# Two layers of attention and routed experts on one core: the router's last steps moved, and four values loaded at a time

## What was changed

The last two batches get a routing of their own each (batch 6 with two token tiles, batch 7 with two). Batch 7's router parts come one to three steps earlier, the first row index one step later. The last attention outputs are kept one step earlier and projected ahead of the step's `Y`. On VectorE the routing work of the late steps stands ahead of the expert tile's operations. `place` reads `run` and `cnt` in another order. In odd steps ScalarE does its latent and logit copies ahead of the second head's exponentials. Tile and expert numbers are loaded up to four at a time.

```diff
 NF = sum(NS)
 GROUPS = [(4 * g, min(4 * g + 4, NS[0])) for g in range(5)] + [(NS[0] + 4 * g, min(NS[0] + 4 * g + 4, NF)) for g in range(3)]
 NG = len(GROUPS)
+FIRST_OF = {a: g for g, (a, b) in enumerate(GROUPS)}
 GROUP_OF = {n: g for g, (a, b) in enumerate(GROUPS) for n in range(a, b)}
 
 BACK = ((0, 4), (4, 8), (8, 12), (12, 14), (14, 16))
...
 BIG = 3.0e38
 MASKED = 1.0e30
 
-ROUTED = {1: (0, 4), 3: (4, 8), 5: (8, 12), 7: (12, 16)}
-ROUTE_NO = {1: 0, 3: 1, 5: 2, 7: 3}
+ROUTED = {1: (0, 4), 3: (4, 8), 5: (8, 12), 6: (12, 14), 7: (14, 16)}
+ROUTE_NO = {b: r for r, b in enumerate(ROUTED)}
 NR = len(ROUTED)
 VALUES = {0: (0, 0), 1: (0, 1), 2: (0, 2), 4: (0, 3)}
 for _b in range(1, NB):
...
 FILLS = [16 * len(b) for b in BLOCKS]
 D_W = 5 + 2 * NE
 LAST = {NU + 1: (0, 1, 2, 3), NU + 2: (4, 5), NU + 4: (6, 7)}
+LAST_KEEP = NU + 3
 
 
 
...
 PRE = {"a": -7, "a2": -5, "b": -4, "c": -3}
 PRE_0 = {"a": -6, "a2": -4, "b": -3, "c": -2}
 
-LAST_POST = {"sums": 69, "a": 70, "b": 71, "c": 72, "lg": 73, "d": 75, "place": 75}
+LAST_POST = {"sums": 68, "a": 69, "b": 70, "c": 70, "lg": 71, "d": 71, "place": 72}
 POST = {"a": 14, "b": 15, "c": 16, "lg": 16, "d": 18, "place": 18}
 GATES = (15, 25)
-INDEX = {60: (0, 0), 61: (0, 1), 76: (1, 0), 77: (1, 1), 78: (1, 2)}
+INDEX = {60: (0, 0), 62: (0, 1), 73: (1, 0), 74: (1, 1), 75: (1, 2)}
 
 WE = 512 + 128 + 4
 
...
     wq3 = t["w_qkv"].rearrange("(d c h) x -> c d h x", c=3, h=16)
     ysv = [d.rearrange("(s p) d -> p s d", p=128) for d in ys_dram]
 
+    def load(engine, values, a, b, most):
+
+        return nc.values_load_multi_w_load_instructions(
+            values[0:1, a:b], engines={engine}, min_val=0, max_val=most,
+            skip_runtime_bounds_check_because="the index bounds it: experts by a minimum, rows by the chunk's size")[1]
+
 
 
     bank_of = {}
...
             for _ in range(2):
                 if to_send and s <= NU and (s % 2 == 0 or s > 56):
                     send()
+            if (b := post_at(s, "place")) is not None and b in ROUTED:
+                to_send.extend((j, ROUTE_NO[b], b) for j in range(*ROUTED[b]))
+                while to_send and b >= NB - 2:
+                    send()
             if 0 <= n - 2 < NF:
                 back(n - 2)
-            if (b := post_at(s, "place")) is not None and b in ROUTED:
-                to_send.extend((j, ROUTE_NO[b], b) for j in range(*ROUTED[b]))
-                while to_send and b == NB - 1:
-                    send()
 
         return step
 
...
         return ps[5] if n < 18 else ps[0]
 
     def pe_steps(st):
+        experts = [None] * 4
         causal = st == 1
         U0, B0 = NU * st, NB * st
         kH, kL = (a_lth, a_ltl) if st else (a_xth, a_xtl)
...
             t0, t1 = ROUTED[b]
             n8 = 8 * (t1 - t0)
             r = NR * st + ROUTE_NO[b]
-            PX = spare(("cnt", r), a_cnt, r + 1)
+            PX = spare(("cnt", r), a_cnt, r + 1, 3 if b == NB - 2 else None)
             pe.wait_ge(v_hot, r + 1)
             if r == 0:
                 pe.wait_ge(p_set, k["tri"])
...
             i.then_inc(t_fh, 1)
 
         def Y(n):
-            e = pe.value_load(f_ei[0:1, n:n + 1], min_val=0, max_val=NE - 1)
+            if n in FIRST_OF:
+                experts[0:4] = load(mybir.EngineType.PE, f_ei, *GROUPS[FIRST_OF[n]], NE - 1)
+            e = experts[n - GROUPS[GROUP_OF[n]][0]]
             pe.wait_ge(a_fr, NF * st + n + 1)
             if n:
                 pe.wait_ge(v_fy, NF * st + (n if y_bank(n) is y_bank(n - 1) else n - 1))
...
             if s % 2 and 5 <= s < NU + 4:
                 PV(s - 5)
                 PV(s - 4)
-            if s == LAST_POST["d"]:
-                post_d(NB - 1)
+            if s in LAST:
+                out_last(*LAST[s])
+            if s == LAST_POST["b"]:
+                post_b(NB - 1)
             if 2 <= n < NF + 2:
                 Y(n - 2)
-            if s in LAST:
-                out_last(*LAST[s])
             for g in range(NG):
                 if n == max(GROUPS[g][0] - 2, -1):
                     XT(g)
...
 
         def after(s):
 
-            if (b := post_at(s, "b")) is not None:
+            if (b := post_at(s, "b")) is not None and b < NB - 1:
                 post_b(b)
             if (b := post_at(s, "c")) is not None:
                 post_c(b)
-            if (b := post_at(s, "d")) is not None and b in ROUTED and b < NB - 1:
+            if (b := post_at(s, "d")) is not None and b in ROUTED:
                 post_d(b)
             if st == 0:
                 extra(s)
...
             n = s - F0
             if NU < s < NU + 2:
                 expo(s - 2)
-            if s % 2 == 0 and 6 <= s < NU + 5:
+            if s % 2 == 0 and 6 <= s < LAST_KEEP:
                 keep(s - 6)
             if 0 <= s < NU:
                 T(s)
             if s % 2 and 3 <= s < NU:
+                if st and (b := pre_at(s, "c", st)) is not None:
+                    pre_c(b)
+                after(s)
                 expo(s - 3, (1,))
             if s in VALUES:
                 values(*VALUES[s])
             if (b := pre_at(s, "b", st)) is not None:
                 pre_b(b)
-            if st and (b := pre_at(s, "c", st)) is not None:
-                pre_c(b)
-            if s < NU:
-                after(s)
+            if not (s % 2 and 3 <= s < NU):
+                if st and (b := pre_at(s, "c", st)) is not None:
+                    pre_c(b)
+                if s < NU:
+                    after(s)
             if 4 <= s < NU + 4:
                 TR(s - 4)
             if 2 <= s <= NU:
...
                 out(b)
             if 0 <= n < NF:
                 relu(n)
+            if s == LAST_KEEP:
+                keep(NU - 2)
             for g in range(NG):
                 if n == max(GROUPS[g][0] - 2, -1):
                     XT(g)
...
     def place(t0, t1, r):
         n = t1 - t0
         c = cnt[:, 0:16 * n].rearrange("p (a t e) -> p a t e", a=2, e=NE)
+        V(dve.tensor_copy(bas[:, 0, :], run[:, :]))
         dve.wait_ge(a_cnt, r + 1)
-        V(dve.tensor_copy(bas[:, 0, :], run[:, :]))
-        for j in range(1, n + 1):
-            V(dve.tensor_tensor(bas[:, j, :] if j < n else run[:, :], c[:, 1, j - 1, :], bas[:, j - 1, :], ALU.add))
-        b = bas[:, 0:n, :]
-        dve.tensor_tensor(b, c[:, 0, :, :], b, ALU.add).then_inc(v_used, 1)
+        for j in range(1, n):
+            V(dve.tensor_tensor(bas[:, j, :], c[:, 1, j - 1, :], bas[:, j - 1, :], ALU.add))
+        dve.tensor_tensor(run[:, :], c[:, 1, n - 1, :], bas[:, n - 1, :], ALU.add).then_inc(v_c, 1)
+        v_n[0] += 1
+        V(dve.tensor_tensor(c[:, 0, :, :], c[:, 0, :, :], bas[:, 0:n, :], ALU.add))
+        V(dve.tensor_tensor(c[:, 0, :, :], c[:, 0, :, :], hot[:, 0:n, :], ALU.mult))
+        dve.tensor_reduce(posf[:, 0:n], c[:, 0, :, :], AX, ALU.add).then_inc(v_used, 1)
         dve.wait_ge(v_used, r + 1)
-        V(dve.tensor_tensor(b, b, hot[:, 0:n, :], ALU.mult))
-        V(dve.tensor_reduce(posf[:, 0:n], b, AX, ALU.add))
         dve.tensor_copy(posi[:, t0:t1], posf[:, 0:n]).then_inc(v_pos, 1)
 
     def start_rows(c):
...
         return bass.AP(o.tensor, o.offset, [list(o.ap[0]), [4096 - 256 * h - 128, 2], [1, 128]])
 
     def dve_steps(st):
+        experts = [None] * 4
         causal = st == 1
         U0, B0 = NU * st, NB * st
 
...
             if n == 0:
                 dve.wait_ge(v_mn, 2 * (U0 + NU))
                 dve.wait_ge(d_w, 16 * D_W)
-            e = dve.value_load(f_ei[0:1, n:n + 1], min_val=0, max_val=NE - 1)
+            if n in FIRST_OF:
+                experts[0:4] = load(mybir.EngineType.DVE, f_ei, *GROUPS[FIRST_OF[n]], NE - 1)
+            e = experts[n - GROUPS[GROUP_OF[n]][0]]
             if NF * st + n >= 4:
                 dve.wait_ge(v_fy, NF * st + n - 3)
             dve.tensor_copy(f_w1[n % 4][:, :], w1[:, bass.ds(e, 1), :].rearrange("p a n -> p (a n)")).then_inc(v_fw, 1)
...
                 start_rows(0)
             if NU < s < NU + 3:
                 weigh(s - 3)
-            if s % 2 == 0 and 6 <= s < NU + 5:
+            if s % 2 == 0 and 6 <= s < LAST_KEEP:
                 keep(s - 6)
             if (b := pre_at(s, "b", st)) is not None:
                 pre_b(b)
...
                 weigh(s - 2)
             if (b := pre_at(s, "a", st)) is not None:
                 pre_a(b)
+            if s == LAST_KEEP:
+                keep(NU - 2)
             if s == LAST_POST["sums"]:
                 out_last()
+            if s > NU:
+                routes(s)
             if 0 <= n - 2 < NF:
                 Y(n - 2)
             if n == -1:
...
             if s >= NU and (b := post_at(s, "a")) is not None:
                 post_a(b)
                 post_a2(b)
+            if s <= NU:
+                routes(s)
+            if st == 0:
+                next_weights(n)
+            if n in GATES:
+                gates(GATES.index(n))
+            if st and 25 <= n < 31:
```

(15 more changed lines are left out.)

## The program it belongs to

```python
x = x + attn_a(layernorm(x))      # 16 heads of 64, relative bias
x = x + ffn(layernorm(x))
x = x + attn_b(layernorm(x))         # causal, keys and values from a latent of 128
x = x + ffn(layernorm(x))

def ffn(xt):                          # xt: 2048 x 128
    probs = softmax(xt @ Wr + br)
    idx, gates = argmax(probs), max(probs)
    xn = layernorm(xt) * ln_g + ln_b
    h = relu(xn @ W1[idx] + b1[idx])  # 512 wide
    return (h @ W2[idx] + b2[idx]) * gates
```

## Baseline

| | us |
|---|---|
| median of three runs (lowest, highest) | 721.05 (720.85, 721.81) |
| the profiled execution | 723.84 |
| its span in the trace | 722.6 |
| TensorE busy in the span | 676.5 (94%) |
| ScalarE busy | 547.5 (76%) |
| VectorE busy | 485.8 (67%) |
| GpSimd busy | 369.3 (51%) |

### Profiler output for the unedited kernel

The page is one execution under the profiler, slowest core; times in us unless marked ns, Lnnn a source line. Parts: engine busy times, 40 slices in busy tenths (PEclk is TensorE's granted clock), DMA queues, the critical chain, the costliest instruction groups (busy, mean ns, idle before and its releaser), DMA issues.

```text
span 722.6 us, 18810 instructions
## 1 busy us (share of the span) xinstructions
PE 676.5 (94%) x5568; PEld 566.8 (78%) x5568; DVE 485.8 (67%) x2139; ACT 547.5 (76%) x1808; POOL 369.3 (51%) x675
## 2 busy tenths in 40 slices
PE   5899999999999999899899999999999999899894
PEld 4678787878787878689897877787878787779894
DVE  3776767676767677845755767686677767855634
ACT  3787888888888888756667979797888889765562
POOL 2353545574556456425753545446455744725653
PEclk9999999999999999999999999999999999989997
DMA  8899999950000000140220000000000000020132
GB/s 280 155 191 189 175 280 187 191 95 3 2 8 9 1 3 16 42 156 28 66 61 18 3 2 1 2 3 16 2 1 10 9 1 3 27 59 22 45 88 81
DMA packets 77203, 45.70 MB, mean 63 GB/s; under 512 B 8421, under 2 KB 74360, under 8 KB 76848
## 3 DMA queue, kind: packets, MB, share of 16 engines
q1 hardware_dynamic: 72000, 39.22, 27.4%
q0 software_dynamic: 2944, 4.23, 1.9%
q10 hardware_dynamic: 2160, 1.05, 0.5%
HBM read 18.34 MB, written 27.97 MB: 64 GB/s over the span
## 4 chain that ended last, share of the span: by engine, by line
PE 73%; DVE 10%; issue 6%; ACT 4%; POOL 3%; DMA 2%; SPq 1%; DVEq 0%; POOLq 0%; ACTq 0%
PE ps L383 14%; PE ps L474 13%; PE ps L509 12%; PE ps L378 8%; PE ps L380 7%; PE ps L379 7%; PE ps L619 5%; PE ps L609 5%; DVE ring L1060 3%; ACT ring L781 2%; POOL ring L288 1%; POOL xs_scratch L276 1%; PE ps L546 1%; DMA xs_scratch<-xn,posi 1%; DVE T L1046 1%
## 5 line engine op out<-in xcount | busy, mean ns | idle before, releaser
L288 POOL TENSOR_SCALAR ring<-ring,rs 128x256 f32<-128x256 f32 (+1 forms) x500 | 221.4, 460 | 228.2 <-DVE rs L1071 227.7
L781 ACT ACTIVATE ring<-ring,mn 128x256 f32<-128x256 f32 (+1 forms) x512 | 243.3, 487 | 0.0
L474 PE MATMUL ps<-qk 64*128 64x256 f32 (+1 forms) x1024 | 122.4, 372 | 7.2 <-DVE x L1106 3.5
L383 PE MATMUL ps<-ident,ring 128*128 128x128 f32 x896 | 123.1, 277 | 2.5 <-POOL ring L288 2.0
L509 PE MATMUL ps<-pt,v 128*64 128x256 f32 (+1 forms) x1024 | 112.2, 361 | 0.5 <-ACT pt L768 0.3
L383 PEld LDWEIGHTS ps<-ident,ring 128*128 128x128 f32 x896 | 103.1, 144 | 9.9 <-POOL ring L288 3.4
L474 PEld LDWEIGHTS ps<-qk 64*128 64x128 f32 x1024 | 83.5, 190 | 31.5 <-issue 23.2
L781 ACT ACTIVATION_READ_ACCUMULATOR ring<-ring,mn 128x1 f32 x512 | 103.5, 202 | 0.0
L509 PEld LDWEIGHTS ps<-pt,v 128*64 128x64 f32 x1024 | 66.0, 137 | 45.1 <-issue 15.0
L749 ACT COPY qk<-ps 128x512 f32<-128x512 f32 x128 | 74.7, 584 | 26.3 <-PE ps L380 25.3
L295 POOL DMA_INDIRECT ys_scratch<-f_ys,f_xs x60 | 62.4, 1040 | 59.9 <-DVE f_ys L1194 50.6
(11 more groups left out here) (178 smaller groups left out, 1310.9 us busy)
## 6 DMA issues: line engine op xcount, KB each, us to landing
xs_scratch<-padt SPq DMA_DIRECT2D x16, 1032.0 KB, 18.1
w<-in_W SPq DMA_DIRECT2D x16, 256.0 KB, 5.3
xs_scratch<-padt SPq DMA_DIRECT2D x4, 967.5 KB, 17.5
f_xs<-xs_scratch SPq DMA_DIRECT2D x60, 64.5 KB, 1.8
T<-in_bias SPq DMA_DIRECT2D x1, 1536.0 KB, 13.5
xn<-ys_scratch SPq DMA_DIRECT2D x6, 256.0 KB, 3.7
bu<-in_w_kv_up SPq DMA_DIRECT2D x1, 1024.0 KB, 7.0
ys_scratch<-f_ys,f_xs POOLq DMA_INDIRECT x60, 2.3
```

Source lines behind the costliest of these rows:

```text
L288: i = pool.tensor_scalar(ring[:, hh, it, 0:w], ring[:, hh, it, 0:w], rs[:, q], 1.0, ALU.mult, ALU.mult)
L383: return pe.transpose(out, src, ident[:, :])
L474: i = pe.matmul(PS[u % 2][hh][:, 256 * it:256 * it + w], qk[rows, 128 * it:128 * it + 128], qk[rows, 256:256 + w], start=True, stop=True)
L781: i = act.activation(ring[:, hh, it, 0:w], ring[:, hh, it, 0:w], ACT.Exp, bias=mn[:, q], scale=-1.0, accum_out=sm[:, q])
```

## On the chip

The edit saved 2.4% of the run time.

| | us |
|---|---|
| before, median of 8 runs (lowest, highest) | 722.18 (720.85, 725.54) |
| after, median of 8 runs (lowest, highest) | 705.00 (703.15, 706.23) |
| ratio, 95% interval | 0.9755 (0.9734 to 0.9776) |
| the profiled execution after, its span | 705.4, 704.1 |

The account below looks back on a forecast made before the run. The prediction took each attention stage's end as TensorE-bound, except where TensorE stands still for the router's chain. Its terms summed as 721.05 - 15.3 + 2.5 + 3 = 711.3, so about 711.5 us, range 704 to 719.

Parts of the forecast that it names:

- Loading values four at once: Value loads on the engines: loading four at once touches engines that then set nothing, counted as zero.
- The copy ahead of the exponentials: Stage 2: scores wait six times for VectorE's `x` addition behind ScalarE's latent copy; moving that copy ahead gains 3.5 us.
- The first row index: Index to step 62: removes at most 4.6 us of `ph` gaps and 4.6 of low clock, 2.5 kept for losses behind it.
- The last gather: Last row gather stalls TensorE twice; routing the last two batches apart, placement three steps earlier, should remove 2.6 us.
- the 3.1 us that the forecast counted for it: Matmul time lost to the low clock, 0.69 of full over 10 us, right behind a `ph` gap: 3.1 us.
- New stalls of 3 us: Steps 70 and 71: the shorter router chain leaves TensorE little to hide other engines' work; about 3 us over both stages.
- The way to the other side: Index at step 62 delays last scores, gap and low clock return, router stalls exceed gather's gain: near 724 us; slower 0.12.

## Review

### Why the prediction was right in sign and too small

The forecast was 711.5 us, 9.5 under the 721.05 known then, and the kernel takes 705.0. The main cause of the measured gain is two parts of the change which the forecast put at 3.5 us and at zero: ScalarE's copies ahead of the second head's exponentials, and loads of row and expert numbers up to four at a time, without a bounds computation. Put alone into the kernel before, they bring it from 723.45 to 707.85 us.

- **"Loading values four at once touches engines that then set nothing; I count zero."** This is the step that failed most. With single loads put back alone the changed kernel takes 715.54 us, 10.5 more; on SyncE alone 4.9 more, on VectorE alone 6.0 more. SyncE's loads set when the first four tiles' gathered rows land, and TensorE then waits 2.19 and 1.93 us for them. The kernel before, with single loads too, had no such wait. Its first row index stood a step earlier, so it is most likely the forecast's own move of the index that put these loads on the path; single loads with the index put back were not run. VectorE's loads sit between a tile's addition and the next weight copy, in the steps where the router's work fills the same queue. The number of loads matters little: one load per value without the bounds computation takes 706.16 us.
- **The copy ahead of the exponentials, 3.5 us.** The mechanism was right and the size off. With the order put back alone the kernel takes 715.52 us, 10.5 more. The term took the six waits of the scores for the `x` addition. It left out six more in stage 2 for the logit copy, which the trace names "issue" (2.1 us), and six in stage 1 (1.1 us), and it priced each wait by its idle time (0.60 us), where tearing the group of scores apart cost 0.88.
- **The first row index, 4.6 + 4.6 - 2.5 us.** The forecast took the gap ahead of the transposes of `ph` (the router's normalized rows) and the low clock behind it as gained, less what moves with the index. This fell. With the index back at step 61 alone the kernel takes 704.59 us, the same. The gap and the low clock do go, but the index then stands ahead of VectorE's copy of the transposed softmax weights (the PT copy) and the last scores, and in stage 2 TensorE waits 1.49 us and 0.84 us there. The 2.5 us kept for this was far too little. Nor does the gap alone set the clock: with the index put back, the gap of 2.29 us in stage 2 is there and the granted clock stays at 1.00, so the 3.1 us that the forecast counted for it there are not the gap's alone; what else lowered it before stays open. The move also makes the index itself longer, as told below.
- **The last gather, 2.6 us.** The forecast gave this to the split of the last two batches. The waits went, but the split is not needed for it: with the two routed together again, four scatters and a placement at step 75, the kernel takes 705.33 us and waits 0.2 us for rows. ScalarE's order and the new loads, put alone into the kernel before, leave 1.5 of the 2.6 us.
- **New stalls of 3 us.** The forecast expected them from the shorter chain of the late router. After has 1.6 us of waits for `ph` among the expert tiles and 2.1 for tile additions (0.6 before), so the size was fair, but by luck: with the late router put back to its old steps the same waits stand (1.6 and 2.0 us). They come with the other moves, the order within the steps or the outputs kept earlier, as the kernel with ScalarE's order and the new loads alone lacks them. The waits for GpSimd's weighing grew as well, from 2.0 to 5.3 us, and fall to 3.4 with the first index put back.
- **The way to the other side**, that the index holds up the last scores, is what happened to that term, but without the low clock (1.00 in both places); the other parts outweighed it.

The terms were 6.7 and 2.6 where 0 was measured, and 3.5 and 0 where 10.5 and 10.5 were. Misses in both directions cancelled in part, and so the sum stayed near. The two parts undone singly add up to 21 us, more than the whole gain, because the new loads are worth more once the router's work has moved. By the traces, in the stretches of router and experts of the two stages, they are worth 5.9 us on the kernel before (put in together with ScalarE's order, which moves these stretches by 0.3 us at most) and 11.3 on the changed kernel. The same stretches show what the router's moves do, index and orders included: under single loads they cost 1.6 us, with the new loads they bring 3.8. The medians agree within their spread: the changed kernel with single loads gains 7.6 us on the kernel before (723.13 - 715.54), 2.9 less than ScalarE's order is worth, and the changed kernel is 2.9 us under the one with the order and loads alone. The moves were never put alone into the kernel before, and singly the two that were undone, the first index and the late router's steps, are worth nothing that can be measured. Which of the others brings it stays open.

### What to carry to other kernels

Price a copy that frees a PSUM bank by the group of matmuls it tears, not by the idle time shown, and count the waits without a named releaser at the same line. Instructions that the busy times leave out, such as loads of numbers into registers and the bounds computation behind them, lie in an engine's queue all the same: list them for each engine before calling a change to them free. Moving work to another step of an engine that runs in order is only worth what the operations now behind it can spare. And what a part is worth depends on the others: the same loads gave 5.9 us without the router's moves and 11.3 with them.

### What the runs showed of the hardware

A value loaded from SBUF into a register took 269 ns on SyncE and 304 on VectorE at the median, and one instruction for up to four values 582 and 672. The Trainium skill, page "DMA: Bandwidth & Descriptors", section "Latency and other measured facts", gives a floor of about 600 ns for `tensor_load` and says that the compiler unrolls it four times; here a single one stays at about half that. The bounds computation and assertion behind a load took 170 ns on SyncE (152 + 18) and 213 on VectorE (190 + 23), and leaving them out gave back 9.4 us.

VectorE's two larger index operations (`f_g`) took 0.87 and 0.77 us after (starts at 614.59 and 615.50), where GpSimd scaled `xn` at that moment with two-input operations:

```profile
614.57 0.73 POOL L322 TENSOR_TENSOR xn<-xn,lng 128x256 f32<-128x256 f32 x1 [0.75 <-DVE xn L978]
615.37 0.73 POOL L325 TENSOR_TENSOR xn<-xn,lnb 128x256 f32<-128x256 f32 x1
```

With the index at step 61, beside GpSimd's one-input weighing, the same two on VectorE:

```profile
611.68 0.32 DVE L1183 TENSOR_TENSOR f_g<-iota_s,f_e 128x152 f32<-128x152 f32 x1
612.03 0.37 DVE L1186 TENSOR_TENSOR f_g<-f_g,f_e 128x152 f32<-128x152 f32 x1
```

Each of the slow ones ends only after GpSimd's operation beside it, 0.95 us lost in the two. The Trainium skill, page "SBUF — State Buffer", section "SBUF: two separate sides", says that a VectorE operation with two SBUF inputs and a GpSimd operation that reads SBUF hold their shared ports for a whole instruction each; the rows at step 62 agree. Those at step 61 do not: GpSimd's weighing, which multiplies `ring` in SBUF by one value per row, runs beside both, and VectorE's two operations are not held up:

```profile
611.69 1.88 POOL L296 TENSOR_SCALAR ring<-ring,rs 128x128 f32<-128x128 f32 x4 [0.68 <-DVE rs L1090]
```
